# Expert tables, turned heads and logits moved across the seam between attention and routed experts

## The diff under test

Five moves. VectorE: the counts of the first table come after slot 29 (before: after slot 28) and its rows after slot 30 (before: after slot 29). TensorE: the turned heads of batch 29 and the first gathered tile are transposed in slot 31 ahead of the weighted sums of batch 30 (before: after slot 31). In the turns the logits and ranks (`small`) come behind layer two (before: ahead of it). The last quad's ranks are taken in slot 38 and its places in slot 39 (before: 39 and 40), the last four scatters in slots 39 and 40 (before: 40 and 41). The last table's counts, `past` and rows, and experts are computed in tiles 8, 8, 9 and 10 (before: counts and rows in tile 9, experts in tile 10).

```diff
--- before.py
+++ after.py
@@ -38,7 +38,7 @@
 QA = 5
 NA = 4 * QA - NE + 1
 NZ = NT - NA
-TAIL = LAST - NB + 1
+TAIL = LAST - NB
 
 C_ID, C_LT, C_ONE, C_MASK, C_FIRST, C_REGION, C_TRI, C_JT = 0, P, 2 * P, 3 * P, 3 * P + 4, 3 * P + 12, 3 * P + 20, 3 * P + 84
 C_HALF = C_JT + NZ
@@ -210,6 +210,12 @@
             r = (i - shift) // 4
             return r if (i - shift) % 4 == 0 and quad(r) else None
 
+        def ranked(i):
+
+            if i == 4 * (QUADS - 1) + 10:
+                return QUADS - 1
+            return quad_if(i, 11) if i < NB + 4 else None
+
         def moved(eng, name, m, c):
 
             eng.wait_ge(S[f"{name}{c % NG6}"], 16 * (m + c // NG6 + 1))
@@ -439,7 +445,7 @@
 
             def normed2_t(q, i):
 
-                r = quad_if(i - 2, 11)
+                r = ranked(i - 2)
                 W(pe, "q_ready", min((i + 3) // 2 + 1, PAIRS))
                 W(pe, "v_sb", min((i - 1) // 2 + 1, PAIRS))
                 W(pe, "lg_in", q)
@@ -451,7 +457,7 @@
                 ins.then_inc(S["x2T_ps"], 1)
 
             def small(i):
-                q, r = pair_if(i, 7), quad_if(i, 11)
+                q, r = pair_if(i, 7), ranked(i)
                 if q is not None:
                     W(pe, "x2T_sb", q + 1)
                     for k in range(2):
@@ -471,6 +477,12 @@
 
                 for _ in range(count):
                     mm(psT[3][:, 0:P], Idle[:], Idle[:], start=True, stop=True)
+
+            def load(m, c):
+
+                moved(pe, "g_in", m, c)
+                W(pe, "g_sb", NG6 * m + c)
+                nc.tensor.transpose(psX[:, 0:P], G[:, c % NG6, D:2 * D], ident).then_inc(S["g_ps"], 1)
 
             pe.wait_ge(S["idle_set"], 1)
             spin(32)
@@ -506,6 +518,10 @@
 
                 if seq(i + 2):
                     scores(i + 2)
+                if i == NB - 1:
+
+                    late_heads_t(NB - 3, 0)
+                    load(0, 0)
 
                 if seq(i - 1):
                     weighted(i - 1)
@@ -516,12 +532,6 @@
                     spin(12)
                 if i % 2:
                     small(i)
-
-            def load(m, c):
-
-                moved(pe, "g_in", m, c)
-                W(pe, "g_sb", NG6 * m + c)
-                nc.tensor.transpose(psX[:, 0:P], G[:, c % NG6, D:2 * D], ident).then_inc(S["g_ps"], 1)
 
             def layer1(m, c):
                 t, u = NG6 * m + c, c % NU
@@ -582,13 +592,11 @@
                     load(m, c + 1)
                 if i is not None and pair_if(i, 7) is not None:
                     normed2_t(pair_if(i, 7), i)
-                if i is not None and i % 2:
-                    small(i)
                 if c >= 1:
                     layer2(m, c - 1)
-            late_heads_t(NB - 3, 0)
-            load(0, 0)
-            all_tiles(pe, turn, TAIL, NG6)
+                if i is not None:
+                    small(i)
+            all_tiles(pe, turn, NG6 + NU, NG6)
             layer3(0, NT - 2)
             layer2(0, NT - 1)
             layer3(0, NT - 1)
@@ -721,7 +729,7 @@
             W(act, "qm_ready", PAIRS)
             transposed(0, 0)
             A(warm[:], C[:, C_HALF:C_HALF + 1], ACT.Gelu).then_inc(S["passed"], 1)
-            all_tiles(act, turn, TAIL, NG6)
+            all_tiles(act, turn, NG6 + NU, NG6)
             hidden2(0, NT - 1)
 
         @block.vector
@@ -848,7 +856,7 @@
                                 ).then_inc(S["x2_ready"], 1)
 
             def slot(i):
-                rc, rp = quad_if(i, 10), quad_if(i, 12)
+                rc, rp = quad_if(i, 10), quad_if(i, 12) if i < NB + 5 else quad_if(i, 11)
                 q = pair_if(i, 8)
                 if q is not None:
                     logits(q)
@@ -910,9 +918,11 @@
                                      ntile[:].unsqueeze(1).to_broadcast([P, NE, NE]), op=ALU.mult))
                 link(V.tensor_reduce(cum[:], cumw[:], axis=AX.X, op=ALU.add))
 
-            def experts_past(count):
+            def past_all(count):
                 link(V.tensor_tensor(past[:, 0:count], C[:, C_JT:C_JT + count].unsqueeze(2).to_broadcast([P, count, NE]),
                                      cum[:].unsqueeze(1).to_broadcast([P, count, NE]), op=ALU.is_ge))
+
+            def rows_past(count):
                 link(V.tensor_tensor(pastn[:, 0:count], past[:, 0:count],
                                      skip[:].unsqueeze(1).to_broadcast([P, count, NE]), op=ALU.mult))
                 link(V.tensor_reduce(tdone[:, 0:count], pastn[:, 0:count], axis=AX.X, op=ALU.add))
@@ -931,7 +941,8 @@
 
             def first_rows():
                 link(V.tensor_scalar(skip[:], ntile[:], -float(P), float(REGION), op0=ALU.mult, op1=ALU.add))
-                experts_past(NA)
+                past_all(NA)
+                rows_past(NA)
                 V.tensor_tensor(trow_i[:, 0:NA], tdone[:, 0:NA], C[:, C_ROWA:C_ROWA + NA], op=ALU.add
                                 ).then_inc(S["tables"], 1)
 
@@ -954,9 +965,12 @@
                 link(V.tensor_tensor(cnti[:], taken[:], C[:, C_ROUND:C_ROUND + NE], op=ALU.subtract))
                 tiles_before()
 
+            def last_past():
+                link(V.scalar_tensor_tensor(skip[:], ntile[:], float(P), skip[:], op0=ALU.mult, op1=ALU.add))
+                past_all(NZ)
+
             def last_rows():
-                link(V.scalar_tensor_tensor(skip[:], ntile[:], float(P), skip[:], op0=ALU.mult, op1=ALU.add))
-                experts_past(NZ)
+                rows_past(NZ)
                 link(V.scalar_tensor_tensor(tdone[:], tdone[:], ends[:, 0:1], C[:, C_ROW:C_ROW + NZ],
                                             op0=ALU.add, op1=ALU.add))
                 V.tensor_scalar(trow_i[:, NA:NT], tdone[:], float(WB), None, op0=ALU.min).then_inc(S["tables"], 1)
@@ -995,10 +1009,9 @@
                     dve.wait_ge(S["ones_ready"], 4)
                     dve.wait_ge(S["base_ready"], 1)
                 slot(i)
-                if i == NB - 4:
+                if i == NB - 3:
                     first_counts()
-                if i == NB - 3:
-                    first_rows()
+            first_rows()
             experts_of(0, NA)
             first_taken()
             dve.wait_ge(S["tables"], 2)
@@ -1019,8 +1032,10 @@
                     last_counts()
                 turn(m, c)
                 if c == TAIL:
+                    last_past()
+                if c == TAIL + 1:
                     last_rows()
-                if c == TAIL + 1:
+                if c == TAIL + 2:
                     experts_of(NA, NZ)
                     dve.wait_ge(S["tables"], 4)
             all_tiles(dve, step, 2 * NG6, NU)
@@ -1107,7 +1122,7 @@
             def scatters(i):
 
                 return {28: [15, 16], 29: [17, 18], 30: [19], 32: [20, 21, 22], 33: [23], 36: [24, 25], 37: [26, 27],
-                        40: [28, 29], 41: [30, 31]}.get(i, [i - 13] if 0 <= i - 13 < 15 else [])
+                        39: [28, 29], 40: [30, 31]}.get(i, [i - 13] if 0 <= i - 13 < 15 else [])
 
             def slot(i):
                 if rstd_load(i) is not None:
```

## What the kernel has to compute

```python
# x, ctx: (32, 128, 128)
h = layernorm(x)
Q, K, V = h @ Wq.T + bq, ctx @ Wk.T + bk, ctx @ Wv.T + bv      # 16 heads of 8
x = x + softmax(Q K^T / sqrt(8)) V @ Wo.T + bo
t = layernorm(x).reshape(4096, 128)
e = argmax(t @ Wr + br)                                        # one of 8 experts
h = gelu(t @ W1[e] + b1[e])                                    # 128 -> 512
h = gelu(h @ W2[e] + b2[e])                                    # 512 -> 256
x = x + h @ W3[e] + b3[e]                                      # 256 -> 128
```

## The kernel as it stood

| | us |
|---|---|
| median of 3 runs | 339.47 (337.6 to 339.6) |
| profiled execution | 338.25, its span 336.5 |
| TensorE (PE) busy | 314.1 (93%) |
| GpSimd (POOL) busy | 213.7 (64%) |
| ScalarE (ACT) busy | 207.4 (62%) |
| VectorE (DVE) busy | 202.0 (60%) |
| one tile of the experts from 234 us on | about 3.24 |

### One profiled run, no edit

How to read it: one execution, slowest core, us unless ns; L and a number is a source line. 1 busy time by engine, 2 the same in 40 slices (tenths; PEclk the granted TensorE clock), 3 DMA queues, 4 the chain that set the end, 5 groups by cost and what they waited for, 6 DMA issues and landing times.

```text
span 336.5 us, 11120 instructions
## 1 busy us (share of the span) xinstructions
PE 314.1 (93%) x3627; PEld 265.9 (79%) x3627; DVE 202.0 (60%) x650; ACT 207.4 (62%) x597; POOL 213.7 (64%) x359
## 2 busy tenths in 40 slices
PE   8769999999999999999998899999999999999980
PEld 8645767777777777777776689998999999999970
DVE  2073777777878888888788665486344443444410
ACT  2126777787676786777865855555656666566630
POOL 5775367766888989989974377856434445344441
PEclk9976999999999999999999999999999999999995
DMA  4999940000000100101011311223212122121100
GB/s 138 279 384 406 381 74 2 2 2 3 3 18 18 37 31 18 36 19 33 31 49 51 96 66 56 81 87 103 65 55 64 48 70 60 56 70 44 51 11 1
DMA packets 19166, 26.07 MB, mean 77 GB/s; under 512 B 3206, under 2 KB 14343, under 8 KB 19121
## 3 DMA queue, kind: packets, MB, share of 16 engines
q1 hardware_dynamic: 16336, 19.04, 18.3%
q0 software_dynamic: 2784, 6.45, 5.4%
HBM read 17.85 MB, written 7.95 MB: 77 GB/s over the span
## 4 chain that ended last, share of the span: by engine, by line
PE 79%; POOL 5%; issue 4%; DVE 3%; DMA 2%; SPq 2%; ACT 2%; POOLq 1%; ACTq 0%; DVEq 0%
PE bank L551 17%; PE bank L311 10%; PE bank L385 9%; PE bank L535 8%; PE bank L368 6%; PE bank L562 4%; PE bank L318 4%; PE bank L334 3%; PE bank L430 3%; PE bank L458 2%; PE bank L437 2%; PE bank L349 2%; PE bank L431 2%; DVE NM L745 2%; POOL scratch L1103 2%
## 5 line engine op out<-in xcount | busy, mean ns | idle before, releaser
L745 DVE TENSOR_REDUCE NM<-bank 128x4 f32<-128x512 f32 x128 | 84.5, 674 | 28.0 <-PE bank L368 27.9
L608 ACT ACTIVATE Ex<-bank 128x512 f32<-128x512 f32 x128 | 70.6, 613 | 33.7 <-PE bank L318 33.7
L551 PE MATMUL bank<-H,W2s 128*128 128x128 f32 x624 | 76.5, 276 | 0.0
L1152 POOL DMA_INDIRECT out<-OUT,G x39 | 39.1, 1004 | 56.5 <-DVE OUT L984 52.3
L551 PEld LDWEIGHTS bank<-H,W2s 128*128 128x128 f32 x624 | 72.7, 192 | 0.0
L968 DVE COPY Ws<-WAll 128x774 f32 x39 | 22.9, 587 | 62.9 <-PE bank L562 59.3
L703 ACT ACTIVATE H<-bank,Ws 128x128 f32<-128x128 f32 x78 | 28.7, 367 | 48.0 <-PE bank L551 48.0
L694 ACT ACTIVATE H<-bank,Ws 128x128 f32<-128x128 f32 x156 | 44.5, 368 | 4.9 <-PE bank L535 2.4
L535 PE MATMUL bank<-GT,Ws 128*128 128x128 f32 x312 | 41.6, 276 | 1.6 <-ACT GT L685 1.0
L1103 POOL DMA_INDIRECT scratch<-Rows,pos x32 | 33.7, 1053 | 11.5 <-DVE pos L829 6.2
L311 PE MATMUL bank<-Qm,Kf 32*128 32x512 f32 x256 | 39.1, 669 | 0.9 <-DVE NM L745 0.9
(11 more groups left out here) (115 smaller groups left out, 502.7 us busy)
## 6 DMA issues: line engine op xcount, KB each, us to landing
G<-scratch SPq DMA_DIRECT2D x39, 128.5 KB, 2.1
W2All<-in_w SPq DMA_DIRECT2D x8, 512.0 KB, 11.0
WAll<-in_wa SPq DMA_DIRECT2D x8, 387.0 KB, 10.4
Rows<-in_x SPq DMA_DIRECT2D x7, 256.0 KB, 5.7
ctxs<-in_ctxT SPq DMA_DIRECT2D x7, 256.0 KB, 5.9
scratch<-PadTile SPq DMA_DIRECT2D x9, 128.5 KB, 11.2
out<-OUT,G POOLq DMA_INDIRECT x39, 2.4
B<-in_b SPq DMA_DIRECT2D x1, 512.0 KB, 14.1
```

Source lines behind the costliest of these rows:

```text
L551: ins = mm(ps2[h][:, 0:P], W2s[:, u, f * D2 + h * P:f * D2 + (h + 1) * P], H1[:, u, f, :], start=(f == 0), stop=(f == 3))
L608: A(Ex[:, n % 2, t * 512:(t + 1) * 512], psT[t][:, :], ACT.Exp, scale=SCALE).then_inc(S["exp_done"], 1)
L745: V.tensor_reduce(NM[:, n % 2, 32 * t:32 * t + NJ], (psT[0], psT[1], psS[0], psS[1])[t][:, :].rearrange("p (a b) -> p a b", b=P), axis=AX. ...
L1152: G_.indirect_dma_start(out=out, out_offset=bass.IndirectOffsetOnAxis(ap=G[:, c % NG6, 2 * D:ROW].bitcast(I32), axis=0), in_=OUT[:, c % NU ...
```

## Measured

Change in run time: +1.2%.

The changed kernel took 342.85 us (median of 6 runs, 339.78 to 344.26) beside 338.61 us for the kernel before (6 runs, 337.6 to 339.6): 1.0116 times, with a 95% interval of 1.0068 to 1.0165. It became about 4 us slower. All ratios leave out three slow executions (one of the kernel before and one each of two kernels of the experiments), which the medians still hold. The profiled execution took 344.26 us, its span 342.5 us; it is the longest of the six, so the differences between the two traces are some 1.4 us larger than between the medians.

A forecast was written before the change was run, and what follows sets the result against it. TensorE was taken as the bound, so gains had to come from its idle stretches between 175 and 234 us. +0.7 - 1.6 - 0.6 - 0.3 + 1.4 + 0.3 = -0.1 us gave 339.3 us, range 336.9 to 341.4.

The forecast's parts named there:

- Moving the first counts behind slot 29's maxima: TensorE, scores of batch 31: two scores no longer wait for quotients behind five small VectorE instructions, about -0.5 us.
- Putting the logits behind layer two: TensorE, the turns: the three waits for x2T go, -1.6 us.
- spreading the last table: TensorE, last table spread over three tiles: the wait for Ws goes, -0.6 us.
- The heads were to wait for the residual of batch 27: Slot 31: this residual moves from 186.84 to about 187.6 us, so the weighted sums start some 1.3 us later.
- Ranks behind layer two: GpSimd: scatters and stores slip about 0.5 us; TensorE's 0.45 us wait for gathered tile 8 grows by about 1.4 us.
- The step of +0.7 us net: Slot 31: heads and first tile ahead of sums start layer one about 1.2 us later; net of 0.5 us, +0.7 us.
- The step of +0.3 us: TensorE: a second wait for a gathered tile, behind last scatters now ahead of stores for tiles 4 and 5, +0.3 us.
- the 0.3 us that the last quad's ranks were to save: TensorE: the ranks of the last quad leave a waiting spot, -0.3 us.
- The prediction's way to slower, at 342.6 us: Late first gathered tile holds TensorE 3 us before slot 31's sums; GpSimd chain gives back the logits' saving: 342.6 us.

## Looking back

### Why no change was forecast and the kernel became 4 us slower

**The main cause.** Two of the change's moves make TensorE stand still for more than 2 us in one piece, and in the traces its granted clock falls to 0.50 (half of full speed) behind each of these waits. The first move puts the transposes of batch 29's heads and of the first gathered tile ahead of slot 31's weighted sums: TensorE waits 2.33 us there for VectorE's residual of batch 27, and then runs at half speed for about 10 us. The second issues the last four scatters one slot sooner on GpSimd, and so two of them ahead of the store that gathered tile 10 waits for (tiles are counted from 0): TensorE waits 2.58 us for that tile, and then runs some 3 us at half speed. With both moves the kernel took 342.85 us (1.0116 times before, 1.0068 to 1.0165). With the two transposes alone put back behind the sums it took 339.29 us (1.0017), with the scatters alone put back 339.78 us (1.0021), with both put back 336.00 us (0.9921, 0.9886 to 0.9957). Each costs about 1%, and what is left of the change gains about 0.8%.

**The clock is shown apart from the wait.** With 8 idle products in place of most of the wait in slot 31, the sums start as late (186.56 us, 186.74 without) and the clock stays at 1.00. From the sums' start to gathered tile 3 TensorE then needs 11.01 us instead of 15.12. So in the trace this wait costs 2.2 us itself and 4.1 us by the clock behind it. That trace is of the longest of six runs; by the medians the idle products save 2.7 us, and putting the transposes back saves 3.6 us. The low clock is not that one trace's: averaged over the whole kernel, the median granted clock of the runs is 0.964 with both moves and 0.966 with the scatters alone put back, the two kernels with the 2.3 us wait, and 0.975 to 0.982 in all the others, the kernel before among them. The Trainium skill ("TensorE: Matmul & The Clock Gate", "Part 1: The HAM clock gate") tells of two levels of TensorE's clock, half and full, and that activity releases the throttle. The trace agrees: 0.50 and 1.00 are the levels seen, that is 1.2 and 2.4 GHz.

**Where the prediction held.**
- Moving the first counts behind slot 29's maxima was to free two scores of batch 31, -0.5 us: their 0.31 us wait is gone, and TensorE came to the seam about 0.5 us sooner than the clock's earlier return accounts for.
- Putting the logits behind layer two was to take away 1.6 us of waits for x2T, spreading the last table 0.6 us for Ws: both are gone from the list of TensorE's waits.
- The heads were to wait for the residual of batch 27, which the moved counts and table push back: from slot 30's reciprocal to this residual are 6.48 us, before 5.30.
- Ranks behind layer two were to hold scatters and stores back, so that the wait for gathered tile 8 grows from 0.45 to about 1.9 us. Tiles 7 and 8 together were waited for 1.30 + 0.53 = 1.83 us (1.27 + 0.54 us with both moves put back): the size is as forecast, but most of it fell on tile 7, which the prediction doesn't name.

**Where it failed.** Its sum priced each wait at its own length and had no term for TensorE's clock. The step of +0.7 us net, for the heads and the first tile ahead of slot 31's sums, took the sums to start 1.3 us later. Counted from the end of the slot's transposes they started 2.16 us later, as the residual came 1.34 us later against these transposes and not 0.8; and 4.1 us lost at half speed came on top. The step of +0.3 us, for a second wait behind the last scatters, was mis-sized: TensorE waited 2.58 us for gathered tile 10, and the clock fell behind it (the 16 records of layer two took 3.48 us instead of about 2). The store that this tile's gather waits for was issued behind two scatters at 224.38 us and landed 4.10 us later; with the scatters alone put back it was issued at 220.55 us and landed in 2.3 us. No row shows the 0.3 us that the last quad's ranks were to save: the rank product at 219.49 us in the kernel before has no wait of its own. (339.47 less 0.1 is 339.4 and not 339.3, which weighs nothing here.)

The prediction's way to slower, at 342.6 us, named the right two places, a hold of 3 us at the sums and the GpSimd chain, but slower by over 1% was given a chance of 0.10. That 342.6 lies so near the measured 342.85 us is in part luck: this way too left out the clock, and the first gathered tile, its reason for the hold, was not late (its transpose follows the heads' at 186.54 us without a wait).

**What stays open.** With the two transposes alone put back behind the sums, the clock still fell for some 3 us behind 186 us in the profiled execution, where the waits ahead of it are of 0.51 and 0.66 us. The kernel before and the one with the scatters put back as well have the same two waits there, and their clock stayed at 1.00. So a wait's length alone doesn't decide whether the clock falls, and from which length on it mostly does is not shown. The wait for gathered tile 10 was not filled with products either, so that the share of the clock in its cost is read from the traces only. Why its store took 4.10 us to land is open too. The heads' move alone, made on the kernel before, took 339.51 us (1.0034, 0.9990 to 1.0079); there TensorE waited 0.99 and 0.67 us in two pieces, and the clock stayed at 1.00 in that trace. Which of the two, the shorter total or the piece of work between, keeps the clock up was not separated.

### What to carry to other kernels

Before an instruction is moved up on a busy TensorE, look at the finishing time of its latest input, not at the wait that the move removes: here heads whose last input ended at 186.25 us were put ahead of sums that had all they needed at 184.48 us, when ScalarE's copy of the heads before (184.11 us, 0.37 us long) ended. Price a long wait on a busy TensorE with the half speed that can follow it, in this kernel 4.1 us behind 2.33 us; where such a wait can't be avoided, idle products in it were cheaper by the medians (340.15 us against 342.85 us). And on a queue that serves both stores and scatters, keep ahead what the next gather waits for: with the scatters put back behind that store the kernel took 339.78 us.

### What the runs showed of the hardware

A wait of 2.32 to 2.33 us on a TensorE that had been busy nearly without a gap since 40 us was followed by about 10 us at a granted clock of 0.50, in both traces that have this wait (with all moves, and with the scatters alone put back); with 2.05 us of idle products in the same place the clock stayed at 1.00. Behind waits of 2.47 to 2.78 us for gathered tile 10 the half speed lasted about 3 us, in three traces. Behind waits of 0.51 and 0.66 us it fell for about 3 us in one trace and not in two others. A store issued between two pairs of scatters took 4.10 us to land in the changed kernel, and under 3 us, by the gather behind it, in the kernel before.
